# The first feed-forward's routing put into the second attention layer, and the second feed-forward's split between its attention layer and its own loop

## The chip, the cores and the metric

One core of one Trainium2 chip runs the whole program. The core has five engines with their own instruction streams, synchronised by semaphores: TensorE (PE, with its weight loads as PEld), VectorE (DVE), ScalarE (ACT), GpSimd (POOL), and SyncE (SP), which here only issues DMA. The metric is the device time of one execution in microseconds, the median of several runs.

## The reference

Two decoder layers on x of 8 x 256 x 256 (batch, sequence, width), each with three residual steps on a normalised x:

```python
x = x + _L0_attn_ref(_layernorm(x), ...)             # 16 heads, keys within 64 positions
x = x + _L0_xattn_ref(_layernorm(x), ctx, ctx, mask, ...)
x = x + _L0_ffn_ref(_layernorm(x), ...)              # first feed-forward
x = x + _L1_attn_ref(_layernorm(x), ...)             # a memory updated by gradients, in chunks of 64
x = x + _L1_xattn_ref(ctx, ctx, _layernorm(x), ...)
x = x + _L1_ffn_ref(_layernorm(x), ...)              # second feed-forward
```

The first feed-forward is a mixture of 8 experts with a fixed capacity of 2048 / 8 = 256 rows: `scores = softmax(xf @ router_w)`, the two best experts of each row, and for each of the two choices the rows of an expert, in the order of their index and up to 256 of them, go through `gelu(xe @ w1) @ w2` and come back weighted by their score. The second feed-forward runs all 8 experts and a shared one on every row: `activation = sqrt(softplus(x @ W + expert_bias))`, of which the two largest stay as the weights of the routed experts, `silu(x @ rW1 + rb1) @ rW2 + rb2` for each expert, plus the shared expert.

## The kernel before, in words

The 2048 rows lie in SBUF as `X`, 16 tiles of 128 rows, two tiles to a batch (B = 8 batches, TJ = 2). The program runs four sections one after the other. `attention_*(first=0)` does the first two attention layers as one stream of 16 batch passes g (g = 0 to 7 the window layer, g = 8 to 15 the second attention layer, on the context). `experts_*` is the first feed-forward. `memory_*` is the second layer's memory. `attention_*(first=2)` does the third attention layer (g = 16 to 23) and `ffn_*` the second feed-forward, whose first parts run inside that attention layer.

In an attention section every engine has one loop over slots s (`slots`, L354), 16 slots (the heads) to a batch. `due(first, s, offset)` (L358) says which batch has its turn for a step that lies `offset` slots behind the batch's first, so the order on every engine is written by hand, in slot numbers. Scores and their maxima are worked out 10 slots ahead. In a slot, PE does `scores` or `scores_across` (L930, L946) and `attend` (L996, L1001), DVE finds row maxima (L599), ACT does `exponentials` (L1189), POOL adds the two halves of the weights (`add_halves`, L755, one 128x256 addition per slot, 16 per batch). Once a batch, PE projects queries, keys, values and the output (`project_out`, L1015), DVE adds the residual (L626) and takes the row statistics (L300). `group_root` (L560) works out the reciprocal standard deviation of a group of batches on DVE by a chain of small operations (L568).

The first feed-forward starts when all 16 passes have ended. `norm_dve` (L270) takes mean and deviation of all 16 tiles with a square root on ACT. Then, batch by batch, DVE normalises (L1275), PE transposes by `ident` (L1293), ACT copies, PE multiplies by the router (L1304) and DVE copies the logits. After four batches, `choose` (L1347) makes the softmax and ranks each score against the seven others, two matmuls count (L1465, L1466), and `place` (L1363) turns the counts into row numbers; the other four follow. POOL then issues 32 indirect DMA (L1444), one for each tile and choice, that scatter the normalised rows with their number (`tok`, 257 wide) to `xe_rows` in DRAM. SP loads the rows back by expert, PE transposes them (L1480) and the expert matmuls begin (L1492). The weights of experts 0 and 1 (`load_weights`, L1539) are loaded before, into places of `arena`, from the moment the second attention no longer needs `arena` (`s_wt`).

In the third attention layer POOL normalises the rows of the second feed-forward (`normalise_rows`, L393, two 128x256 operations a batch) and adds its bias (L398), PE transposes (L405) into `xT_all`, and computes the logits of two batches at a time (`router_logits`, L419). Batches 6 and 7 come after the last output projection. `expert_weights` (L450) turns logits into the weights `cf`, the first 12 tiles in the attention and the last 4 (`ROUTED`) at the start of `ffn_*`, with exponential, logarithm and silu tables loaded by ACT there (L438, L448, L2132). The ffn loop then runs 9 hidden layers (`hidden`, L493) and 9 output matmuls (`expert_outputs`, L503, L505) a batch; `turn_weights_of` (L2094) transposes a batch's weights.

## Time and profile before

| | |
|---|---|
| median of 3 runs | 1815.05 us (1814.61 to 1826.84) |
| the profiled execution | 1818.71 us, span 1816.9 us |
| mean granted TensorE clock of it | 0.942 |
| busy, share of the span | PE 88%, PEld 67%, DVE 53%, ACT 38%, POOL 31% |
| second attention layer ends, first feed-forward starts | 472.94 us (last output projection) |
| first matmul of the experts | 556.03 us |
| third attention layer's last output projection | 1668.55 us |

The busy share of PE is high over the whole, but stage by stage it is not: in the page's 40 slices PE has tenths of 0 and 1 around slices 10 to 13, with the granted clock at 5 tenths beside it. So the rows further down are read by stretch. A `--windows` row is a stretch of the span with the busy time of each engine in it and, in brackets, how many instructions; PEclk is the granted clock as a share of full speed.

### The profile page before, as it was taken

The numbers are of one execution on the slowest core, as the hardware profiler recorded it, in microseconds if no ns is written. First come the engines' busy times: TensorE is split into PE (matmuls) and PEld (weight loads), VectorE is DVE, ScalarE is ACT, GpSimd is POOL, SyncE is SP. The second block draws the span as 40 slices with busy tenths as digits, with TensorE's granted clock in tenths as the row PEclk, the third lists the DMA queues.
The fourth block names the chain that finished last, engine by engine and source line by source line (L and its number), as shares of the span: only waits on it lengthen the run. The fifth ranks groups of instructions, "written<-read, shape, count | busy, mean of one in ns | idle before, by whom it ended". The sixth has DMA issues, their size and how long they took to land.

```text
span 1816.9 us, 31308 instructions
## 1 busy us (share of the span) xinstructions
PE 1597.8 (88%) x10409; PEld 1225.4 (67%) x10409; DVE 969.0 (53%) x3225; ACT 686.8 (38%) x1656; POOL 571.8 (31%) x798
## 2 busy tenths in 40 slices
PE   4898999998718999959999999999996788887899
PEld 3666665665515666648889898899885455555787
DVE  6888788787431000136534444444443477877444
ACT  2555555554301211203334333343342456443322
POOL 3665555555161011122011110120100465672100
PEclk8999999999758999969999999999997799988999
DMA  7443432234021332340000000000000332210000
GB/s 163 122 112 89 118 99 63 64 76 129 1 78 48 116 131 80 121 148 1 1 1 1 1 1 0 2 1 1 1 1 12 98 99 74 65 37 1 12 18 18
DMA packets 140177, 100.14 MB, mean 55 GB/s; under 512 B 21878, under 2 KB 133555, under 8 KB 139776
## 3 DMA queue, kind: packets, MB, share of 16 engines
q1 hardware_dynamic: 131888, 89.54, 17.7%
q0 software_dynamic: 3072, 7.45, 1.1%
q10 hardware_dynamic: 5072, 1.26, 0.6%
q8 instruction: 86, 1.41, 0.3%
q14 instruction: 59, 0.48, 0.1%
HBM read 42.11 MB, written 18.91 MB: 34 GB/s over the span
## 4 chain that ended last, share of the span: by engine, by line
PE 61%; issue 13%; POOL 10%; DVE 8%; ACT 4%; DMA 2%; SPq 1%; POOLq 0%; DVEq 0%; ACTq 0%
POOL psums L755 6%; PE bank L1492 6%; PE bank L1504 6%; PE bank L1842 4%; PE bank L1905 3%; PE bank L884 3%; PE bank L1937 3%; PE bank L503 3%; PE bank L493 3%; PE bank L1880 2%; PE bank L996 2%; PE bank L1858 2%; PE bank L930 2%; PE bank L1926 2%; PE bank L1935 2%
## 5 line engine op out<-in xcount | busy, mean ns | idle before, releaser
L755 POOL TENSOR_TENSOR psums<-arena 128x256 f32<-128x256 f32 x384 | 283.0, 744 | 261.2 <-ACT arena L1189 257.9
L1189 ACT ACTIVATE arena<-bank 128x512 f32<-128x512 f32 (+1 forms) x384 | 212.4, 562 | 292.4 <-PE bank L949 267.0
L1794 POOL TENSOR_TENSOR arena<-arena,ones 128x256 f32<-128x256 f32 x64 | 46.4, 725 | 452.6 <-ACT arena L2027 452.5
L930 PE MATMUL bank<-arena 96*128 96x256 bf16 (+1 forms) x768 | 145.8, 274 | 33.6 <-DMA arena<-k_part 14.6
L949 PE MATMUL bank<-arena 98*128 98x256 bf16 (+1 forms) x768 | 142.3, 267 | 3.6 <-ACT arena L1189 3.5
L930 PEld LDWEIGHTS bank<-arena 96*128 96x128 bf16 x768 | 57.9, 100 | 107.1 <-issue 30.5
L1842 PE MATMUL bank<-ctxs,arena 128*128 128x256 f32 (+1 forms) x512 | 120.8, 360 | 0.3 <-issue 0.2
L599 DVE CUSTOM_DVE_ANT_0 masked<-bank,kmask 128x256 bf16<-128x256 f32 x256 | 96.3, 419 | 37.0 <-PE bank L930 36.2
L1492 PE MATMUL bank<-oT,arena 128*128 128x512 f32 x256 | 113.3, 601 | 1.0 <-ACT oT L1522 1.0
L1504 PE MATMUL bank<-arena 128*128 128x256 f32 x512 | 112.6, 380 | 0.7 <-ACT arena L1529 0.7
L596 DVE TENSOR_REDUCE row_top<-bank 128x2 f32<-128x512 f32 x128 | 86.0, 685 | 44.4 <-PE bank L930 43.1
L1652 DVE TENSOR_TENSOR arena<-bank,C 128x192 f32<-128x192 f32 x128 | 45.6, 356 | 117.3 <-PE bank L1868 114.6
L1504 PEld LDWEIGHTS bank<-arena 128*128 128x128 f32 x512 | 96.6, 190 | 15.0 <-ACT arena L1529 1.5
L1529 ACT ACTIVATE arena<-bank 128x512 f32<-128x512 f32 x64 | 38.2, 598 | 172.7 <-PE bank L1492 172.7
L949 PEld LDWEIGHTS bank<-arena 98*128 98x128 bf16 x768 | 75.6, 99 | 36.8 <-ACT arena L1189 4.9
L996 PE MATMUL bank<-arena,va 128*32 128x256 f32 (+1 forms) x1536 | 99.5, 378 | 0.7 <-ACT arena L1189 0.7
L1454 POOL DMA_INDIRECT out_rows<-arena,target x32 | 31.1, 972 | 211.2 <-DVE arena L1425 206.3
L599 DVE CUSTOM_DVE_ANT_0 masked<-bank,band 128x192 bf16<-128x192 f32 x256 | 79.1, 351 | 33.1 <-PE bank L930 32.2
L1842 PEld LDWEIGHTS bank<-ctxs,arena 128*128 128x128 f32 x512 | 91.0, 194 | 7.9 <-issue 0.7
L1492 PEld LDWEIGHTS bank<-oT,arena 128*128 128x128 f32 x256 | 49.3, 193 | 60.5 <-issue 58.7
L617 DVE RECIPROCAL inverse<-bank 128x256 f32<-128x256 f32 x48 | 84.0, 1750 | 8.8 <-PE bank L1001 8.7
L518 DVE SCALAR_TENSOR_TENSOR X<-bank,cf,X 128x256 f32 (+1 forms) x128 | 56.0, 480 | 57.4 <-PE bank L503 57.1
(337 smaller groups left out, 3538.2 us busy)
## 6 DMA issues: line engine op xcount, KB each, us to landing
arena<-k_part SPq DMA_DIRECT2D x288, 64.0 KB, 2.4
arena<-q_part SPq DMA_DIRECT2D x282, 64.0 KB, 2.4
arena<-in_L_ffn_w SPq DMA_DIRECT2D x16, 1024.0 KB, 8.1
xe_rows<-arena SPq DMA_DIRECT2D x16, 257.0 KB, 4.4
arena<-xe_rows SPq DMA_DIRECT2D x16, 257.0 KB, 8.7
out_rows<-arena SPq DMA_DIRECT2D x16, 256.0 KB, 4.2
ctxs<-in_ctx SPq DMA_DIRECT2D x16, 256.0 KB, 3.1
arena<-in_L_attn_w_kv SPq DMA_DIRECT2D x2, 1024.0 KB, 4.9
```

What stands on the lines that cost most here:

```text
L518: ins = nc.vector.scalar_tensor_tensor(X[:, b * TJ + j, :], bank[3 + e % 3][:, j * D:(j + 1) * D], cf[:, b * TJ + j, e:e + 1], X[:, b * TJ ...
L596: nc.vector.reduce_max(row_top[:, i, :], src[:, 0:TJ * cols].rearrange("p (j k) -> p j k", j=TJ), AX.X).then_inc(s_mx, 1)
L599: last = nc.vector.tensor_tensor_reduce(masked[:, i % 2, j, 0:cols], src[:, j * cols:(j + 1) * cols], mask[:, j, 0:cols], 1.0, -3.0e38, AL ...
L617: nc.vector.reciprocal(inverse[:], bank[4 + f][:, S:2 * S]).then_inc(s_rc, 1)
L755: nc.gpsimd.tensor_tensor(psums[:, i % 8, :], probsT[:, i % 8, 0, :], probsT[:, i % 8, 1, :], ALU.add).then_inc(s_ps, 1)
L930: last = nc.tensor.matmul(bank[i % 2][:, j * cols:(j + 1) * cols], qS[0:STACK, g % 2, head_of(i), j * P:(j + 1) * P], kS[0:STACK, g % 2, h ...
L949: last = nc.tensor.matmul(to[:, k * cols:(k + 1) * cols], kS[0:SHIFTED, g % 2, head_of(i), k * P:(k + 1) * P], qS[0:SHIFTED, g % 2, head_o ...
L996: nc.tensor.matmul(bank[4 + f][32 * c:32 * c + 32, span(cols, k)], va[:, g % 2, k, 4 * f + c, HD * s:HD * s + 32], probsT[:, (4 * r + c) % ...
L1189: nc.scalar.activation(to, frm, ACT.Exp).then_inc(s_ex, 1)
L1492: last = nc.tensor.matmul(bank[2 + f % 2][:], w1[:, r, k, f * P:(f + 1) * P], xeT[:, k, :], start=k == 0, stop=k == DH - 1)
L1504: last = nc.tensor.matmul(bank[4 + c // 2][:, (c % 2) * D:(c % 2 + 1) * D], hT[:, f, c * P:(c + 1) * P], w2[:, r, f, :], start=f == 0, sto ...
L1842: last = nc.tensor.matmul(to[:, 0:cols], w[:, k, :], x_[:, k, S - cols:S], start=k == 0, stop=k == DH - 1)
```

## The change

**First feed-forward.** Its mean and deviation are now worked out by `group_root` for two batches at a time inside the second attention layer (groups of batches 0-1, 2-3, 4-5, 6-7, where one group of 8 tiles and one after the end stood); the chain gets a 14th operation, `shifted_mean` = -mean x rstd. ACT normalises a row tile in one operation, `Identity(scale x + bias)`, straight into `tok` (L410 now). Each of batches 0 to 5 is normalised, transposed, copied and routed in slots 44 to 50 after that batch's first slot of the second attention (z = s - 128); batches 6 and 7 come in slots z = 140 to 145, after the last output projection. The choice is made for batches 0-3, 4-5 and 6-7 (`CHOICE`) at z = 99, 130 and 144, the placing at z = 116, 140 and 145. Six of the 32 scatters go between POOL's last additions, at z = 122 to 127; 26 follow the loop, in order of the row numbers. `norm_dve`, `rank_dve`, `tokens_*` and `HALVES` go away for this step. Because `tok` lies in `arena` where the weights of expert 1 lay, these are loaded after the rows of expert 0.

**Second feed-forward.** POOL's `normalise_rows` is gone, ACT does it (the same `Identity`). Batches 0 to 3 are done inside the third attention, in slots 44 to 50 after each batch's first; batches 4 to 7 inside the ffn loop's second batch (b = 1). `ROUTED` is 8 and 8 tiles instead of 12 and 4; the second half's exponential, logarithm and the load of silu's table run in b = 2 after e = 3, its weights in b = 2 and 3.

The following pieces are the instruction order of one engine, row by row: line, operation, result and operands, size of the result, count.

POOL at the end of the second attention layer and after it. Before:

```order
L740 TENSOR_TENSOR X<-X,bo 128x512
L755 TENSOR_TENSOR psums<-arena 128x256 x28
L1444 DMA xe_rows<-arena,row 4096x257 x32
L1454 DMA out_rows<-arena,target 4096x256 x32
L1801 MEMSET arena 128x1024 x2
```

and in the changed kernel:

```order
L879 TENSOR_TENSOR X<-X,bo 128x512
L894 TENSOR_TENSOR psums<-arena 128x256 x23
L541 DMA xe_rows<-arena,row 4096x257
L894 TENSOR_TENSOR psums<-arena 128x256
L541 DMA xe_rows<-arena,row 4096x257
L894 TENSOR_TENSOR psums<-arena 128x256
...
L541 DMA xe_rows<-arena,row 4096x257 x27
L1502 DMA out_rows<-arena,target 4096x256 x32
```

The additions (L755, now L894) are those that the last slots wait for; five of the scatters now stand between the last six of them, and 27 behind.

PE at the same place, from the last slots of the second attention to the first transposes of expert rows. Before:

```order
L1001 MATMUL bank<-psums,which 32x256 x4
L1015 MATMUL bank<-Wo,oT 128x256 x4
L1293 MATMUL bank<-ident,ctxs 128x128 x4
...
L1293 MATMUL bank<-ident,ctxs 128x128 x4
L1304 MATMUL bank<-router,oT 128x8 x8
L1465 MATMUL bank<-chosen,earlier 128x128
L1466 MATMUL bank<-chosen,ones 128x128
L1480 MATMUL bank<-ident,arena 128x128 x8
```

and in the changed kernel:

```order
L422 MATMUL bank<-ident,arena 128x128 x4
L437 MATMUL bank<-router,xr 128x8 x4
L1145 MATMUL bank<-arena,va 32x256 x8
L1150 MATMUL bank<-psums,which 32x256 x4
L1166 MATMUL bank<-Wo,oT 128x256 x4
L489 MATMUL bank<-chosen,earlier 128x64
L490 MATMUL bank<-chosen,ones 128x64
L422 MATMUL bank<-ident,arena 128x128 x8
L437 MATMUL bank<-router,xr 128x8 x8
L489 MATMUL bank<-chosen,earlier 128x64
L490 MATMUL bank<-chosen,ones 128x64
L1512 MATMUL bank<-ident,arena 128x128 x8
```

Transposes and router (L1293, L1304, now L422, L437) of six batches stand ahead of the last projection (L1015, now L1166); behind it are those of two batches, and a count of two batches (64 wide).

POOL in the middle of the third attention layer, about one batch of it. Before:

```order
L740 TENSOR_TENSOR X<-X,bo 128x512
L755 TENSOR_TENSOR psums<-arena 128x256 x9
L393 TENSOR_SCALAR Wv<-X,mv,rstd 128x256 x2
L755 TENSOR_TENSOR psums<-arena 128x256 x2
L747 TENSOR_TENSOR qT<-qT,q_part 128x512
L393 TENSOR_SCALAR Wo<-X,mv,rstd 128x256 x2
L755 TENSOR_TENSOR psums<-arena 128x256 x2
```

and in the changed kernel:

```order
L879 TENSOR_TENSOR X<-X,bo 128x512
L894 TENSOR_TENSOR psums<-arena 128x256 x11
L886 TENSOR_TENSOR qT<-qT,q_part 128x512
L894 TENSOR_TENSOR psums<-arena 128x256 x2
L888 TENSOR_TENSOR q_part<-qT,q_part 128x512
L415 TENSOR_TENSOR X<-X,f_sb 128x512
L894 TENSOR_TENSOR psums<-arena 128x256 x3
```

The normalising operations (L393) have left POOL's queue, in which the slots' additions had to wait behind them.

The diff, cut to what is spoken of:

```diff
-        tok = arena[:, 0:NT * ROW].rearrange("p (t d) -> p t d", t=NT)
+        TOK = ((0, 7, 15360), (7, 14, 19456), (14, 16, 12288))
...
+        CHOICE = ((0, 4), (4, 6), (6, 8))
...
-        GROUPS = ((0, 1), (1, B), (0, B // 2), (B // 2, B), (0, 4), (4, 6), (6, 8))
-        ROOTS = {0: (2, 3), 2: (4, 5, 6)}
+        GROUPS = ((0, 1), (1, B), (0, B // 2), (B // 2, B), (0, 2), (2, 4), (4, 6), (6, 8), (0, 2), (2, 4), (4, 8))
+        GROUP_NORM = (0, 0, 1, 1, 2, 2, 2, 2, 5, 5, 5)
+        FROM = {0: 0, 1: 0, 2: B, 5: 2 * B}
+        ROOTS = {0: (2, 3, 4, 5, 6, 7), 2: (8, 9, 10)}
         LAST = B * 2 + B - 1
-        NROOT = 4 + 9
+        NROOT = 4 + 9 + 1
...
-        ROUTED = ((0, TJ * 6), (TJ * 6, NT))
+        ROUTED = ((0, TJ * 4), (TJ * 4, NT))
...
+        TOKENS = {0: (B * H, 6), 2: (0, 4)}
+        ROOTED = ((5, 5, 6, 6, 7, 7, 8, 8), (9, 9, 10, 10, 11, 11, 11, 11))
+
+        def rows_of(k, t):
+
+            return xf[t // TJ % 2][:, t % TJ, :] if k else tok(t)[:, 0:D]
+
+        def normalise_rows(act, k, b):
+
+            act.wait_ge(s_gr, NROOT * ROOTED[k][b])
+            if k:
+                wait_past(act, t_T, B + b - 1)
+            elif b == 7:
+                act.wait_ge(s_zd, 16 * 16)
+                act.wait_ge(s_oz, 16 * 16)
+            for t in range(TJ * b, TJ * b + TJ):
+                nc.scalar.activation(rows_of(k, t), X[:, t, :], ACT.Identity, bias=shifted_mean[:, t:t + 1],
+                                     scale=rstd[:, t:t + 1]).then_inc(t_n, 1)
...
+        def scatter(pool, t, c):
+
+            nc.gpsimd.indirect_dma_start(out=xe_rows[:, :], out_offset=bass.IndirectOffsetOnAxis(ap=row[:, c, t:t + 1], axis=0),
+                                         in_=tok(t), in_offset=None, bounds_check=TOPK * E * CAP - 1,
+                                         oob_is_err=False).then_inc(s_scat, 16)
...
+                rlink(nc.vector.scalar_tensor_tensor, shifted_mean[:, lo:hi], mv[:, lo:hi, 0], -1.0, r, ALU.mult, ALU.mult)
...
+                    for part, at_ in enumerate((99, 101, 102, 103, 109)):
+                        if z == at_:
+                            choose(dve, 0, part)
+                    if z == 115:
...
+                    if z == 140:
+                        copy_counts(dve, 1, bank[7])
+                        for part in range(3):
+                            place(dve, 1, part)
+                    if z in (142, 143):
+                        copy_logits(dve, 0, z - 136, bank[2 + z % 2])
+                    if z == 144:
+                        for part in range(5):
+                            choose(dve, 2, part)
+                    if z == 145:
+                        copy_counts(dve, 2, bank[4])
+                        for part in range(3):
+                            place(dve, 2, part)
...
-                    for p in range(4):
-                        for i in range(2):
-                            if s == (76, 90, 107, 140)[p] + 2 * i:
-                                normalise_rows(pool, 2 * p + i)
-                            if s == (82, 96, 113, 144)[p] + 2 * i:
-                                add_expert_bias(pool, 2 * p + i)
+                    for b in range(4):
+                        if s == H * b + 48:
+                            add_expert_bias(pool, b)
+                else:
+                    if s == B * H + 122:
+                        pool.wait_ge(s_zd, 16 * 16)
+                        pool.wait_ge(s_tid, len(TOK))
+                        pool.wait_ge(s_row, 1)
+                    if B * H + 122 <= s < B * H + 128:
+                        i = s - B * H - 122
+                        scatter(pool, i // TOPK, i % TOPK)
...
+                    if s == lo + H * b + 47:
+                        if b == 0 and not first:
+                            pe.wait_ge(s_small, 16 * SMALL)
+                        pe.wait_ge(s_kc, DH * (min(base + s // H + 2, base + STREAM[first] - 1) + 1))
+                        if b >= 4:
+                            pe.wait_ge(s_res, B + 2 + b)
+                        row_transposes(pe, first // 2, b, bank[6])
+                    if s == lo + H * b + 49:
+                        pe.wait_ge(s_shc, HEADS * (base + s // H) + 2 if s // H < STREAM[first] else HEADS * 2 * B)
+                        router_logits(pe, first // 2, b, bank[7])
...
+                    if s == lo + H * b + 44:
+                        normalise_rows(act, first // 2, b)
+                    if s == lo + H * b + 48:
+                        keep_rows_transposed(act, first // 2, b, bank[6])
...
+            for u, (lo, hi) in enumerate(CHOICE):
+                if u:
+                    pool.wait_ge(s_row, u + 1)
+                for i in range(TJ * lo * TOPK if u else 6, TJ * hi * TOPK):
+                    scatter(pool, i // TOPK, i % TOPK)
...
-            for r in range(2):
-                load_weights(r, r)
+            load_weights(0, 0)
             sp.wait_ge(s_scat, 16 * TOPK * NT)
-            for r in range(2):
-                load_rows(r, r)
+            load_rows(0, 0)
+            load_weights(1, 1)
+            load_rows(1, 1)
...
-            copy_logits(dve, 3)
-            centred_logits(dve, 1)
             accumulate(dve, 0, 7)
-            one_more(dve, 1)
             accumulate(dve, 0, 8)
-            dve.wait_ge(f_xb, 2)
-            for e in range(E + 1):
-                accumulate(dve, 1, e)
-                if e < ROUTE_PARTS // 2:
-                    expert_weights(dve, 1, 2 * e)
-                    expert_weights(dve, 1, 2 * e + 1)
-            with dve.Fori(2, B) as b:
+            for b in range(1, 4):
+                dve.wait_ge(f_xb, b + 1)
+                for e in range(E + 1):
+                    accumulate(dve, b, e)
+                    if b == 2 and e == 0:
+                        copy_logits(dve, 1, 4, bank[6][:, S:], 4)
+                        centred_logits(dve, 1)
+                    if b == 2 and e == 3:
+                        one_more(dve, 1)
+                    if b == 2 and e >= 5:
+                        expert_weights(dve, 1, e - 5)
+                    if b == 3 and e < 4:
+                        expert_weights(dve, 1, e + 4)
+            with dve.Fori(4, B) as b:
...
+                    if b == 1 and e in (2, 4, 6, 8):
+                        pe.wait_ge(s_cfs, 1 + e // 8)
+                        router_logits(pe, 1, 3 + e // 2, bank[6][:, S + TJ * E * (e // 2 - 1):])
+                    if b == 1 and e in (0, 2, 4, 6):
+                        if e:
+                            pe.wait_ge(t_k, B + 3 + e // 2)
+                        row_transposes(pe, 1, 4 + e // 2, bank[7])
...
-            keep_rows_transposed(act, 6, bank[7])
-            keep_rows_transposed(act, 7, bank[6])
             silu(act, 0, E)
             keep_weights(act, 0)
-            exp_of_logits(act, 1)
-            log_of_sum(act, 1)
-            nc.scalar.activation(tiny[:], ident[:, 0:1], ACT.Silu)
-            with act.Fori(1, B) as b:
+            for b in (4, 5):
+                normalise_rows(act, 1, b)
+            for b in range(1, 3):
+                for e in range(E + 1):
+                    silu(act, b, e)
+                    if b == 1 and e in (1, 3, 5, 7):
+                        keep_rows_transposed(act, 1, 4 + e // 2, bank[7])
+                        if e < 4:
+                            normalise_rows(act, 1, 6 + e // 2)
+                    if b == 2 and e == 3:
+                        exp_of_logits(act, 1)
+                        log_of_sum(act, 1)
+                        nc.scalar.activation(tiny[:], ident[:, 0:1], ACT.Silu)
+                    if e == 7:
+                        keep_weights(act, b)
+            with act.Fori(3, B) as b:
...
+            for b in range(4, B):
+                add_expert_bias(pool, b)
```

## Rows read from the trace of the kernel before

**Rows 1.** The page's chain that ended last, by engine:

```profile
PE 61%; issue 13%; POOL 10%; DVE 8%; ACT 4%; DMA 2%; SPq 1%; POOLq 0%; DVEq 0%; ACTq 0%
```

**Rows 2.** Windows around the first feed-forward: stretch, length, busy by engine, granted clock:

```profile
core 0: us, PE busy (x) PEld busy (x) DVE busy (x) ACT busy (x) POOL busy (x), PEclk, DMA share, GB/s
260.99:290.06 29.07, 26.45 (x224) 16.73 (x224) 26.94 (x105) 15.46 (x32) 15.55 (x19) 1.00 0.27 68
400.59:428.22 27.63, 26.53 (x224) 16.81 (x224) 21.60 (x84) 15.24 (x32) 15.68 (x19) 1.00 0.23 57
428.22:454.69 26.47, 21.87 (x192) 11.88 (x193) 19.87 (x80) 11.14 (x22) 11.77 (x17) 0.93 0.56 185
472.94:506.57 33.63, 23.55 (x108) 22.21 (x108) 20.12 (x85) 10.80 (x20) 0.00 (x1) 0.58 0.00 0
506.57:556.03 49.46, 3.17 (x12) 2.53 (x13) 9.95 (x35) 2.33 (x4) 32.08 (x32) 0.50 0.28 97
```

**Rows 3.** Timeline of POOL, first and last of 32 scatters: start, length:

```profile
506.57 1.22 POOL L1444 DMA_INDIRECT xe_rows<-arena,row  x1 [36.72 <-issue]
...
547.12 0.97 POOL L1444 DMA_INDIRECT xe_rows<-arena,row  x1 [0.30 <-issue]
```

**Rows 4.** Timeline of DVE after the last output projection:

```profile
474.97 0.69 DVE L626 TENSOR_TENSOR X<-X,bank 128x512 f32<-128x512 f32 x1 [2.09 <-PE bank L1015]
...
478.91 0.17 DVE L285 TENSOR_SCALAR newton<-newton 128x16 f32<-128x16 f32 x1
...
491.65 0.22 DVE L1352 TENSOR_REDUCE top<-logits 128x8 f32<-128x64 f32 x1
...
496.84 0.30 DVE L1360 TENSOR_SCALAR chosen<-rank 128x64 f32<-128x64 f32 x2
...
500.90 0.28 DVE L1370 COPY total<-bank 128x128 f32<-128x128 f32 x1
...
505.27 0.18 DVE L1390 CAST row<-slot 128x16 uint32<-128x16 f32 x1
```

**Rows 5.** Timeline of PE in the same stretch:

```profile
472.94 1.99 PE L1015 MATMUL bank<-Wo,oT 128*128 128x256 f32 x8 [2.33 <-DVE oT L620]
...
483.78 1.09 PE L1293 MATMUL bank<-ident,ctxs 128*128 128x128 f32 x4
484.66 1.72 PE L1304 MATMUL bank<-router,oT 128*128 128x8 f32 x8
```

**Rows 6.** Lines by form, ACT, 1440 to 1640 us (count, busy, mean ns):

```profile
L1149 ACT ACTIVATE qT<-bank,bq 128x256 f32<-128x256 f32 x12 | 5.0, 473 | 0.0
```

**Rows 7.** Timeline of PE in the third attention layer, transposes and router:

```profile
1598.91 0.66 PE L405 MATMUL bank<-ident,Wv 128*128 128x128 f32 x4
...
1605.94 1.95 PE L419 MATMUL bank<-f_router,arena 128*128 128x8 f32 x16
```

**Rows 8.** One line's instructions, POOL's additions: ns min/median/max:

```profile
L755 POOL TENSOR_TENSOR psums<-arena x384: 714/726/1159, 46.3 to 1659.7; 128x256 f32<-128x256 f32 x192
```

**Rows 9.** Waits, 235 to 455 us: total, times, longest:

```profile
PE bank L946 <- DMA arena<-shift_rows: 2.7, 2, 2.2
```

**Rows 10.** Windows: third attention, three or two output projections apart, and ffn start:

```profile
1420.00:1440.00 20.00, 12.86 (x66) 8.15 (x66) 11.73 (x23) 7.84 (x16) 7.42 (x7) 0.74 0.47 121
1469.28:1548.08 78.80, 69.83 (x625) 44.98 (x625) 62.93 (x106) 46.08 (x95) 46.79 (x57) 1.00 0.34 88
1548.08:1612.10 64.02, 56.43 (x464) 38.55 (x465) 48.08 (x94) 32.72 (x66) 45.67 (x50) 0.92 0.27 64
1612.10:1668.55 56.45, 43.66 (x352) 25.40 (x350) 43.66 (x91) 24.44 (x44) 26.49 (x33) 0.85 0.02 4
1668.55:1714.54 45.99, 39.40 (x169) 33.10 (x170) 25.03 (x86) 13.18 (x25) 7.29 (x6) 0.89 0.02 7
```

**Rows 11.** Lines of POOL, 1440 to 1690 us:

```profile
L393 POOL TENSOR_SCALAR Wo<-X,mv,rstd 128x256 f32<-128x256 f32 x8 | 10.2, 1278 | 0.0
```

**Rows 12.** Timeline of ACT and of PE at the start of ffn:

```profile
1689.56 1.28 ACT L438 ACT_TABLE_LOAD   x1
...
1706.38 0.38 PE L2094 MATMUL bank<-ident,cf 128*8 128x128 f32 x2 [2.07 <-DVE cf L487]
```

More of the change, by code:

```diff
@@ L381, in step @@
             dve.wait_ge(s_rt, steps[0])
[L383 to L384 removed]
+        ROUTED = ((0, TJ * 4), (TJ * 4, NT))
         ROUTE_PARTS = 8
[L386 to L394 removed]
+        EXPS = len(CHOICE)
@@ new lines, in row_transposes, with keep_rows_transposed, router_logits @@
+            last.then_inc(t_T, 1)
+        def keep_rows_transposed(act, k, b, frm):
+            act.wait_ge(t_T, B * k + b + 1)
+            if not k:
+                wait_past(act, s_lg, b - 1)
+            nc.scalar.copy(xT_all[:, :, b * S:(b + 1) * S] if k else xr[:, b % 2], frm[:].rearrange("p (k s) -> p k s", k=DH)).then_inc(t_k, 1)
+        def router_logits(pe, k, b, to):
+            pe.wait_ge(t_k, B * k + b + 1)
+            for j in range(TJ):
+                for m in range(DH):
+                    rows = xT_all[:, m, b * S + j * P:b * S + (j + 1) * P] if k else xr[:, b % 2, m, j * P:(j + 1) * P]
+                    last = nc.tensor.matmul(to[:, j * E:(j + 1) * E], rows, (f_router if k else router)[:, m, :],
+                                            start=m == 0, stop=m == DH - 1)
@@ new lines, in exp_of_choice, with count_choice @@
+        def exp_of_choice(act, u):
+            lo, hi = (TJ * b for b in CHOICE[u])
+            act.wait_ge(s_ctr, u + 1)
+            nc.scalar.activation(expv[:, lo:hi], logits[:, lo:hi], ACT.Exp).then_inc(s_re, 1)
+        def count_choice(pe, u, to):
+            n_ = TOPK * TJ * (CHOICE[u][1] - CHOICE[u][0]) * E
+            pe.wait_ge(s_ch, TOPK * (u + 1))
+            flat = chosen[u][:].rearrange("p c t e -> p (c t e)")
+            nc.tensor.matmul(to[:, 0:n_], earlier[:], flat, start=True, stop=True)
+            nc.tensor.matmul(to[:, n_:2 * n_], ones[:], flat, start=True, stop=True).then_inc(s_pp, 1)
```

409 lines of the change are left out of this document (175 added, 234 removed).

## The prediction, made before the changed kernel was run

> **What bounds the kernel now.** I read the page's chain of waits first. PE carries 61% of it, POOL 10% and "issue" 13% [rows 1]: an engine with 31% busy time and a category of pure waiting hold almost a quarter. A share over the whole span cannot be priced, so I then read windows, cut at the output projections, and there the stretches differ.
>
> In a batch of the second attention layer PE is busy 26.53 of 27.63 us at full clock, DVE 21.60, ACT 15.24, POOL 15.68 [rows 2]. PE is the bound, and any PE work put there is paid for. From the last output projection to the first expert matmul (472.94 to 556.03, 83.1 us) no engine is full: the first 33.6 us are a chain that hops between DVE, ACT and PE at a clock of 0.58, and in the next 49.5 us PE works 3.17 us, while POOL issues 32 scatters in a row [rows 2]. From the first to the last of these it is 547.12 - 506.57 = 40.55 us, 1.31 us apiece [rows 3]. So this stretch is set by one queue that starts late, because the row numbers are ready late (505.27 for the first half) [rows 4].
>
> In the third attention layer the first three batches take 26.27 us each (78.80 / 3) at full clock, the next two 32.0 each with PE busy 28.2, and the last two 28.2 each with PE busy 21.8 [rows 10]. The difference is what stands in POOL's queue: the normalising operations of 1.28 us [rows 11], ahead of the additions of 0.73 [rows 8] that every slot needs. From the last projection there to the end of the ffn's first batches, 45.99 us, PE idles 45.99 - 39.40 = 6.6 us [rows 10].
>
> **First feed-forward, what goes.** I follow the new chain from the same last projection at 472.94, so that a later projection is booked apart as delay. The residual ends at 475.66 [rows 4]. Statistics of two tiles, aggregation of four and fourteen operations of 0.17 us, about 0.2 with their gaps [rows 4], end near 479.9. ACT normalises; I take 0.47 a tile from its operation of the same form and size [rows 6], so 480.8 for the first batch. PE transposes two batches at half clock, 1.09 each, and routes them, 1.72 each [rows 5]; with ACT's copy between them the last logits are there at about 486.6. The choice took 5.5 us for eight tiles (491.65 to 497.14) and the placing 4.6 (500.90 to 505.45) [rows 4]; for four tiles the widest operations halve and the chain of additions is four shorter, so 8.4 with the count: the row numbers are there at 495.0. POOL started 1.3 us after them before [rows 3, 4]; eight scatters remain, and the last starts 7 x 1.31 = 9.2 later: 505.5 instead of 547.1. **Gain 41.6.** A second limit is close behind: 27 scatters queue after POOL's last addition, which is over before PE's wait of 2.33 us ends ahead of the projection, so by 470.6 [rows 5]; 26 x 1.31 later is 504.7. What follows the last scatter stays. The weights of expert 1 now load behind the rows of expert 0, and are wanted a whole expert later; the matmuls of expert 0 cover them, and without that cover the price would be one load.
>
> **First feed-forward, what is paid in the second attention.**
> - PE: transposes 0.66 and half of 1.95 for the router [rows 7], 1.64 a batch. Five of the six batches lie where PE is the bound: 8.2 (bounds 0, if gaps take them, to 9.8).
> - Root chains: the interval with an 8-tile root in it is 29.07 - 27.63 = 1.44 longer [rows 2], as the row maxima queue behind it. Three lie in the stream, 1.3 each: 3.9 (0 to 4.3).
> - Choice and placing of batches 0 to 3 on DVE: 10.1 us by the above, in an interval where DVE has 26.47 - 19.87 = 6.6 free [rows 2]. I take 2 (0 to 10). The choice of batches 4 and 5 falls into the last slots, where DVE has little else.
> - POOL: five scatters stand between the last additions, 5 x 1.31 = 6.5, of which the gaps between the additions take some: 5.2 (0 to 6.5). Behind each waits the `attend` of the last heads, and behind that the last projection.
> - ACT: twelve normalisings of 0.47 and six copies, with 12 us free a batch [rows 2]: 1 (0 to 3). The writing of the row numbers into `tok` and the extra operation of each root: 0.3.
> - SP: only expert 0's weights load in the last batches, half the bytes. There PE waited 2.7 us for rows that a load delayed [rows 9], at a clock of 0.93 [rows 2]: -2.5 (-3 to 0).
>
> The sum is a **delay of 18.1** (bounds near 8 and 30), so the first feed-forward's move brings 23.5.
>
> **Third attention.** The seven intervals are 78.80 + 64.02 + 56.45 = 199.3 [rows 10]. Without POOL's operations I expect 26.3 for the first; 27.9 (26.3 and 1.64 of PE) for the next four, two of which hold a root of 1.2; and 45.5 for the last two, that is their PE work of 43.7 less the two batches' router work of 3.3 [rows 7], and some 5 of waiting that stays. That is 185.8: **gain 13.5** (5 if POOL's operations hid behind other waits, 18 if all waiting goes).
>
> **Start of ffn.** PE's 6.6 of idle time [rows 10] go; two more batches of router work come, 3.3; and in b = 2 ACT does three table loads of 1.28 and two small operations, 4.5 in a row [rows 12], while PE has two hidden layers in hand and then waits about 2.1, as it waited 2.07 in the similar place before [rows 12]. **Gain 1.2** (-4 to 6).
>
> Total 41.6 - 18.1 + 13.5 + 1.2 = 38.2. The profiled execution took 1818.71, 3.7 above the median of the runs: 1780.5 from the one, 1776.9 from the other. I forecast **1778**.
>
> **The skill against the rows.** The window shows PE busy 26.53 of 27.63, and its weight loads 16.81 [rows 2]. The Trainium skill, "Perfetto Trace Analysis", section "Identifying the Most-Contended Engine", says that the matmul row is no measure of headroom and that the weight loads' share is one; by it PE has room, and the 8.2 would be near nothing. I keep 8.2, since nothing in the row but PE comes within 6 us of the interval's length. The row of POOL's additions shows 0.73 as a rule and 1.16 at most [rows 8]: some are held up by 0.43. The same skill, "SBUF — State Buffer", section "Who interferes with whom", says that a VectorE operation with two inputs in SBUF contends with a GpSimd one that reads SBUF. That speaks against this change, which puts such small operations beside POOL's additions; both are rivals below.
>
> **The rivals.**
> 1. *DVE takes over as the bound of the second attention.* About 75 small operations (three roots of 14, the choice and placing) go into it. If each loses 0.43 to a POOL addition, the most that one of these shows [rows 8], that is 32 more on DVE, which has some 6 a batch free; I take half of the 35 that it then lacks: 1778 + 18 = 1796. For it: in the interval with the root DVE is busy 26.94 of 29.07 [rows 2]. Against: the median addition is not delayed. Chance 0.17.
> 2. *PE has room.* The transposes and logits fall into gaps, the delay is 5 or 6 (the scatters alone): 1778 - 12.5 = 1765.5. For it: weight loads at 61% of the window. Chance 0.12.
> 3. *The third attention does not gain.* ACT and DVE waits stand where POOL's did: 1778 + 13.5 = 1791.5. For it: the last two intervals have PE busy only 21.8 of 28.2, with POOL at 13.2 [rows 10], so something else waits there too. Chance 0.09.
> 4. *Slower than before: the granted clock falls in the attention layers.* The added waits break up PE's stream. At 0.74, as a stretch with PE busy 12.86 of 20 shows [rows 10], 26.53 becomes 35.9 in each of five batches (+46) and 23.3 becomes 31.5 in seven of the third layer (+25 over the planned intervals): 1778 + 71 = 1849. It decides from a clock of about 0.83 (26.53 / 0.83 = 32.0, +27, and +12 in the third layer, which is the whole gain). Against: the clock is 1.00 in every full batch shown. Chance 0.05.
>
> **How the numbers follow.** The forecast itself has 0.57. Its own range, by the bounds of the delay and of the third attention, is 1762 to 1793. The range 1756 to 1800 takes in rivals 2 and 3 and most of 1, and leaves out rival 4 and the tails. A measurement of this kernel tells a change from none at about 1%, 18 us, so "faster" means below 1797: nearly all of the forecast and of rivals 2 and 3, half of rival 1: 0.86. Within 1%: 0.10, the rest of rival 1 and the tails. Slower: 0.04.
>
> **What would show it.** In the changed kernel's windows: the stretch from the last projection of the second attention to the first expert matmul at about 41.5 us instead of 83.1; eight scatters behind the last row numbers, with no gap; the last projection about 18 later, at 491; batches of the second attention 1.6 to 3 longer with PE still at full clock; the third attention's seven intervals at 186 in all, with no interval above 30; and one PE wait of about 2 in ffn beside three table loads. The prediction is wrong if an interval of the second attention exceeds 32 (rivals 1 or 4, told apart by the granted clock), or if POOL's additions at the end of it wait for scatters longer than 1.3 each.

## The result, and the profile after

The changed kernel takes 1805.07 us (median of 5 runs, 1803.29 to 1808.8) against 1815.05: a ratio of 0.9941, 95% interval 0.992 to 0.9962. It is shorter by 0.6%, within the 1% that the prediction counts as no change, far from the forecast 1778 and outside the range of 1756 to 1800. The profiled execution took 1808.8 with a span of 1807.1, beside 1818.71 and 1816.9 before.

The page's chain that ended last, by engine, answers to [rows 1]:

```profile
PE 54%; issue 20%; POOL 16%; DVE 5%; ACT 2%; DMA 1%; SPq 0%; POOLq 0%; DVEq 0%; ACTq 0%
```

PE's share fell from 61 to 54%, that of "issue" (time in which an engine waited for nothing that the profile shows) rose from 13 to 20%, and POOL's from 10 to 16%. The chain does not say what these shares cost. (In the page before, the low slices of PE are the 11th and the 12th, with 7 and 1 tenths at a clock of 7 and 5.) The span, cut at the output projections as in [rows 2] and [rows 10], tells where time was won and lost. The column "as predicted" puts the prediction's gains and delays on the rows of before; the last column is an experiment told below.

| stretch, us | before | after | as predicted | e5 |
|---|---|---|---|---|
| start to the projection ahead of the first routed batch | 317.69 | 316.27 | 317.7 | 316.33 |
| the last six batches of the second attention | 155.25 | 193.58 | 173.4 | 171.25 |
| last projection to first expert matmul | 83.09 | 42.54 | 41.5 | 42.38 |
| experts, memory, start of the third attention | 913.24 | 918.47 | 913.2 | 918.38 |
| seven intervals of the third attention | 199.27 | 193.42 | 185.8 | 182.96 |
| from the last projection there to the end | 148.35 | 142.82 | 147.2 | 141.10 |
| span | 1816.9 | 1807.1 | 1778.8 | 1772.4 |

The serial stretch (the third row) is what was forecast, to about one microsecond. Nearly all that it gave is lost again in the second attention layer. Windows of the changed kernel (columns as in [rows 2]): four batches of that layer, then its last two, the stretch behind it, and two intervals of the third layer.

```profile
316.27:350.27 34.00, 30.50 (x233) 19.48 (x237) 26.66 (x103) 16.80 (x35) 15.62 (x19) 0.90 0.30 73
350.27:383.78 33.51, 30.50 (x233) 19.34 (x237) 21.67 (x85) 17.04 (x35) 15.74 (x19) 0.90 0.22 57
383.78:417.98 34.20, 30.49 (x232) 19.25 (x236) 26.76 (x103) 16.91 (x35) 15.60 (x19) 0.90 0.22 56
417.98:450.11 32.13, 29.13 (x232) 18.69 (x237) 21.93 (x87) 17.40 (x36) 15.74 (x19) 0.95 0.19 47
450.11:486.02 35.91, 26.85 (x204) 14.54 (x208) 27.06 (x111) 12.70 (x25) 12.06 (x17) 0.86 0.20 65
486.02:509.85 23.83, 16.65 (x147) 8.85 (x149) 13.55 (x41) 7.45 (x15) 15.54 (x19) 0.86 0.12 40
509.85:543.46 33.61, 10.62 (x40) 9.15 (x40) 15.90 (x75) 4.96 (x9) 22.63 (x24) 0.55 0.23 80
...
1530.23:1561.58 31.35, 27.42 (x221) 17.81 (x221) 21.92 (x37) 17.16 (x35) 16.92 (x20) 0.89 0.28 71
...
1621.69:1643.00 21.31, 17.52 (x177) 9.59 (x177) 19.33 (x35) 11.81 (x23) 11.39 (x16) 1.00 0.08 21
```

A batch that took 27.63 us at a clock of 1.00 now takes 32 to 34 at 0.90 to 0.95. No engine is fuller for it: PE is busy 30.5 of 34, and part of that 30.5 is slow clock. So the question is what stops PE. The waits of PE by line (total, times, longest), in the second attention and in the third:

```profile
PE bank L437 <- ACT xr L429: 11.3, 6, 2.2
PE bank L437 <- ACT arena L429: 9.9, 4, 2.6
```

L437 is the router, L429 ScalarE's copy of the transposed rows. There are ten waits, one for each batch that is routed in an attention layer. One of them in full, PE and ACT from the changed kernel's timeline:

```profile
403.17 0.66 PE L422 MATMUL bank<-ident,arena 128*128 128x128 f32 x4
...
404.52 0.60 ACT L1359 ACTIVATE arena<-bank 128x512 f32<-128x512 f32 x1 [0.93 <-PE bank L1095]
...
405.53 0.36 ACT L1350 CAST shift_rows<-bank 8x256 bf16<-8x256 f32 x1
...
405.91 0.65 ACTq L1352 DMA_DIRECT2D arena<-shift_rows  x1
...
406.66 0.58 ACT L429 COPY xr<-bank 128x512 f32<-128x512 f32 x1 [0.78 <-ACT shift_rows L1350]
...
407.39 1.56 PE L437 MATMUL bank<-router,xr 128*128 128x8 f32 x8 [2.22 <-ACT xr L429]
```

The transposes (L422) are through at 403.8. ScalarE copies them at 406.66, because in its own order the slot's exponentials, the cast of the shift rows and the issue of their DMA come first. PE's next instruction in its order is the router, so PE stands for 2.22 us, and all scores and `attend` steps stand behind it. What that does to the clock stands in windows of 2 us from there:

```profile
404.00:406.00 2.00, 1.17 (x9) 0.51 (x6) 1.92 (x8) 1.36 (x3) 0.80 (x2) 1.00 0.41 101
406.00:408.00 2.00, 0.61 (x5) 0.64 (x5) 1.64 (x7) 1.08 (x2) 1.65 (x2) 0.92 0.41 100
408.00:410.00 2.00, 2.00 (x10) 1.36 (x10) 0.57 (x3) 0.00 (x0) 0.55 (x1) 0.50 0.27 67
410.00:412.00 2.00, 2.00 (x22) 0.91 (x24) 0.29 (x3) 0.60 (x1) 0.73 (x1) 0.50 0.45 109
412.00:414.00 2.00, 1.78 (x16) 0.67 (x9) 0.46 (x3) 0.00 (x0) 0.00 (x0) 0.50 0.27 64
414.00:416.00 2.00, 2.00 (x13) 1.26 (x12) 1.30 (x7) 1.13 (x3) 0.93 (x2) 0.87 0.42 103
```

Behind the wait the granted clock is 0.50, the 1.2 GHz level, for some 6 us, in which PE is busy nearly all the time at half speed: some 3 us more. By this estimate a wait of 2.2 costs about 5. The experiment e5, told below, bears it out: the four full batches are 3.3 to 5.3 longer here than there.

One more loss lies where nothing was changed. The memory section is 4.9 us longer (PE's first matmul there to its first of the third attention: 802.64 to 1408.07, before 806.03 to 1406.52). VectorE's timeline shows two stops, this one and another at 1168.51, at the first instruction of the loop's body, behind each of the loop's two jumps back:

```profile
1022.97 0.74 DVE L1671 TENSOR_SCALAR xn<-X,mv,rstd 128x256 f32 x2 [2.96 <-issue]
```

One of the instruction queues carries 71 packets by the page, and 59 before:

```profile
q14 instruction: 71, 0.58, 0.1%
```

The wait is put down to "issue": nothing that the trace shows was waited for. But two of these packets lie in the 3.4 us around the first stop (1019.9 to 1023.3), and in the kernel before none passes from 1010 to 1180:

```profile
q14 instruction: 2, 0.02, 1.7%
```

### The profile page after: what moved, and what is told of

Read it like the earlier page. It is cut to its first block, busy times and chain, and to the rows that moved or that the text cites. A ratio compares the mean times of both kernels' runs of the same rounds, so it can differ in the third digit from the quotient of the medians.

```text
span 1807.1 us, 31231 instructions
## 1 busy us (share of the span) xinstructions
PE 1598.5 (88%) x10381; PEld 1220.8 (68%) x10413; DVE 982.1 (54%) x3297; ACT 694.7 (38%) x1677; POOL 552.8 (31%) x782
## 4 chain that ended last, share of the span: by engine, by line
PE 54%; issue 20%; POOL 16%; DVE 5%; ACT 2%; DMA 1%; SPq 0%; POOLq 0%; DVEq 0%; ACTq 0%
POOL psums L894 12%; PE bank L1524 6%; PE bank L1536 6%; PE bank L1867 4%; PE bank L613 3%; PE bank L603 3%; PE bank L1930 3%; PE bank L1962 3%; PE bank L1905 2%; PE bank L1883 2%; PE bank L1960 2%; PE bank L1951 2%; PE bank L1903 2%; POOL q_part L888 2%; PE bank L1972 1%
## 5 line engine op out<-in xcount | busy, mean ns | idle before, releaser
L894 POOL TENSOR_TENSOR psums<-arena 128x256 f32<-128x256 f32 x384 | 283.7, 745 | 304.2 <-ACT arena L1359 301.0
L728 DVE RECIPROCAL inverse<-bank 128x256 f32<-128x256 f32 x48 | 84.0, 1751 | 4.7 <-PE bank L1150 4.6
L628 DVE SCALAR_TENSOR_TENSOR X<-bank,cf,X 128x256 f32<-128x256 f32 (+1 forms) x128 | 56.0, 479 | 52.5 <-PE bank L613 51.6
```

The source lines that it names most:

```text
L628: ins = nc.vector.scalar_tensor_tensor(X[:, b * TJ + j, :], bank[3 + e % 3][:, j * D:(j + 1) * D], cf[:, b * TJ + j, e:e + 1], X[:, b * TJ ...
L728: nc.vector.reciprocal(inverse[:], bank[4 + f][:, S:2 * S]).then_inc(s_rc, 1)
L894: nc.gpsimd.tensor_tensor(psums[:, i % 8, :], probsT[:, i % 8, 0, :], probsT[:, i % 8, 1, :], ALU.add).then_inc(s_ps, 1)
```

## The experiments

Theory W: the waits of PE for ScalarE's copy, and the clock behind them, are the loss in the attention layers. Its rivals: L, the added instructions themselves (load); C, a clock that falls for another reason. Theory F, for the memory section: VectorE's loop is fetched again when it lies badly among its instructions. Each experiment edits the changed kernel.

**e1: the copy first in ScalarE's slot.**

```diff
             for s in slots(first):
+                lo, count = TOKENS[first]
+                for b in range(count):
+                    if s == lo + H * b + 48:
+                        keep_rows_transposed(act, first // 2, b, bank[6])
                 if 0 <= s < H * STREAM[first]:
                     exponentials(base + s // H, s % H)
...
-                    if s == lo + H * b + 48:
-                        keep_rows_transposed(act, first // 2, b, bank[6])
```

> Theory W: in each routed batch of an attention layer TensorE stands at the router's matmuls until ScalarE has copied the transposes, because that copy queues behind the slot's exponentials, the shift rows' cast and the issue of their DMA (waits of 2.2 to 2.6 us in the changed kernel, ten of them), and the granted clock is 0.5 for some 6 us behind each wait. Here ScalarE makes that copy first in its slot, nothing else is changed. W expects the waits under 0.7 us, the full batches of the second attention at 29 to 30 us instead of 32.1 to 35.9, those of the third at 27.5 to 29.5 instead of 28.9 to 31.4, the clock near 1.0 in both, and 20 to 35 us less in all (about 1775). Rival L (load): the longer batches come from the added TensorE and VectorE instructions themselves; then the batches change by less than 1 us each and the time by less than 6. Rival C: the clock falls for another reason; then the waits shorten but the clock stays near 0.90, and some 12 us are gained.

Measured: 1783.43 us (1777.92 to 1788.61), ratio to before 0.9808, interval 0.9767 to 0.9849; 22 less than the changed kernel by moving ten copies to the head of their slot in one queue. A batch of the second attention and one of the third, by windows:

```profile
373.89:403.51 29.62, 27.73 (x237) 18.04 (x237) 27.18 (x103) 17.03 (x35) 15.61 (x19) 1.00 0.26 64
...
1537.66:1568.82 31.16, 27.57 (x220) 17.70 (x220) 25.46 (x55) 16.98 (x35) 17.16 (x20) 0.89 0.25 57
```

And the waits left at the router in the second attention:

```profile
PE bank L437 <- ACT shift_rows L1350: 3.4, 5, 0.8
```

In the four full batches of the second attention W holds as forecast (29.04 to 29.62, clock 1.00), and L and C fall there. In the third it missed: 29.6 to 31.2 with the clock still at 0.89 to 0.94. The router now waits for another thing, the cast of the shift rows, since its logits go to the PSUM bank which that cast reads; 0.8 us each in the second attention, and 1.35 to 1.67 in each of the third's four routed batches.

**e2: the copy one slot later.** `s == lo + H * b + 48` becomes `+ 49` for ScalarE's copy.

> The opposite dose: ScalarE makes the copy one slot later than in the changed kernel. W expects each of the ten waits longer by 0.7 to 1.5 us and a time longer by 8 to 20 us. L expects no change beyond 4 us.

Measured: 1818.39, one run. The dose was too small: the six waits of the second attention sum to 13.8 instead of 11.3, 0.4 each, and that layer's six batches take 193.9 instead of 193.6. Most of the 13 us more lies in other stretches, where one run tells little. In the third the four waits sum to 12.1 instead of 9.9, and the seven intervals take 194.3 instead of 193.4. This run supports neither side.

**e4: the wait filled.**

```diff
+                        for _ in range(10):
+                            nc.tensor.matmul(bank[7][:], identb[:], kmaskT[:].rearrange("p k q -> p (k q)"), start=True, stop=True)
                         router_logits(pe, first // 2, b, bank[7])
```

> The wait stays, but TensorE is kept busy in it: ten matmuls of 512 columns, whose results nobody uses (0.22 us each at full clock), stand ahead of each router step. If the clock falls because TensorE stood idle there (W), the granted clock stays near 1.0 in the full batches of the second attention, these shorten by 1.5 to 3 us, and the time by 8 to 25 us, although 2.2 us of work were added to each of 10 batches. If the clock has another cause (C), it stays at 0.90 and the time grows by 0 to 10 us. L expects it to grow by 10 to 22 us, all of the added work.

Measured: 1798.93, one run: 6 less than the changed kernel, a little under the 8 to 25 that W expected. The batch that answers to the third row of the changed kernel's windows:

```profile
380.40:412.08 31.68, 29.80 (x246) 19.02 (x246) 26.78 (x103) 16.91 (x35) 15.61 (x19) 1.00 0.25 62
```

With ten useless matmuls more, the batch is 2.5 us shorter and the clock is 1.00, as in the three other full batches. (The fifth batch is not mended: 38.00 instead of 35.91, at a clock of 0.82.) That separates the two parts of the loss: the clock falls because PE stood idle, and not because of the moved work, which is all still there; L, which expected more time, falls.

**e3: as e1, all scatters behind POOL's last addition.** The six calls of `scatter` in the loop are left out, and the first range behind it starts at 0 instead of 6.

> As e1_copy_first, and all 32 scatters stand behind POOL's last addition, none between the last six. The prediction booked 5.2 us of delay for the five scatters between the additions, and had the queue of 26 or 27 scatters within 1 us of the chain of row numbers. If so, the stretch before the last output projection is 4 to 6 us shorter than in e1_copy_first and the one behind it 4 to 7 us longer, so that both take the same time within 3 us. If POOL's queue has slack behind the loop, this one is faster by 3 to 5 us.

Measured: 1782.32 (1777.55 to 1785.08), ratio 0.98, interval 0.9764 to 0.9836: the same time as e1. Both sizes were smaller than expected: the last batch 20.77 instead of 22.30, the stretch from the last projection to the first expert matmul 43.71 instead of 42.60. The scatters do hold PE up: in e1 it waits for POOL's last additions,

```profile
PE bank L1150 <- POOL psums L894: 3.2, 1, 3.2
```

and here it does not. But the batch is only 1.5 shorter, not the 5.2 that were booked. What takes their place in that batch, whose 20.8 are still 2.5 more than before, stands in VectorE's timeline of this run:

```profile
490.14 0.42 DVE L469 TENSOR_TENSOR ties<-score 128x256 bf16<-128x256 f32 x1
490.60 1.76 DVE L728 RECIPROCAL inverse<-bank 128x256 f32<-128x256 f32 x1
```

The choice of batches 4 and 5 (L469 is its second comparison) stands in the queue ahead of the last heads' normalising (L728), whose input PE had ready near 489.5. That is 1.1 us; together with a wait of PE of 0.82 for the copy of batch 5 it makes up most of the 2.5; I did not run it apart.

This run also says something against W as it stands. In two of the four full batches of the second attention, where its code is that of e1, the same waits of 0.8 us were followed by a fall of the clock (31.24 and 30.67 us at 0.95 and 0.94, against 29.62 and 29.15 at 1.00). So a wait of one length is sometimes paid twice and sometimes once.

**e5: as e1, and the logits go to the bank that the transposes left.**

```diff
-                        pe.wait_ge(s_shc, HEADS * (base + s // H) + 2 if s // H < STREAM[first] else HEADS * 2 * B)
-                        router_logits(pe, first // 2, b, bank[7])
+                        router_logits(pe, first // 2, b, bank[6])
...
-                        copy_logits(dve, first // 2, b, bank[7])
+                        copy_logits(dve, first // 2, b, bank[6])
```

The waits of the next users of both banks are moved with it.

> As e1_copy_first (ScalarE copies the transposes first in its slot), and the router's logits go to the PSUM bank that the transposes just left instead of the bank out of which ScalarE copies the shift rows, so that TensorE need not wait for that copy. In e1_copy_first the wait that was left there was 0.8 us in each routed batch of the second attention at a clock of 1.00, and 1.35 to 1.67 us in the third, at a clock of 0.89 to 0.94. Theory W expects the router's waits near 0 (under 0.4), the second attention's full batches shorter by 0.5 to 0.9, the third's batches at 27.5 to 29.3 instead of 29.6 to 31.2 with the clock at 1.00, and 8 to 14 us less than e1_copy_first (about 1772). Rival L, that the rest of the longer batches is the added work: less than 3 us from e1_copy_first. A third case is that the wait moves to the next step on TensorE that needs either bank; then the same total wait shows at another line.

Measured: 1775.28 (1772.09 to 1780.71), ratio 0.9772, interval 0.974 to 0.9804, 8 less than e1, though the ranges of the two overlap. A batch of the second layer without a root chain, and one of the third with one:

```profile
345.27:373.66 28.39, 27.35 (x232) 18.21 (x236) 21.98 (x85) 16.80 (x35) 15.68 (x19) 1.00 0.27 67
1533.08:1561.37 28.29, 24.57 (x220) 16.34 (x220) 25.24 (x55) 16.74 (x35) 17.07 (x20) 1.00 0.27 63
```

The clock is 1.00 in both, the seven intervals of the third layer take 182.96 instead of 193.42, and the last column of the table at the top comes within a few microseconds of the predicted one in each row but the two at which the prediction missed for other reasons. That the waits for ScalarE's copy and the clock behind them were the loss is shown for the second attention: the router's waits are gone from its full batches, the clock is 1.00, and 22.3 us of the 38.3 lost there have come back.

In the third layer the expectation's third case came true, the wait that moves. The router hardly waits there, but the next step on PE that needs the bank does, until VectorE has copied the logits out of it; in the third attention of e5:

```profile
PE bank L1129 <- DVE logits L443: 5.6, 4, 1.4
```

In e1 the router's four waits summed to 6.1. So about as much waiting is left as in e1, at another place, and what e5 gained there (182.96 against 191.14) is the clock, which now stays at 1.00 in the four routed batches. Why 1.4 us leave it there and 1.35 to 1.67 in e1 did not stays open. In e3, with e1's wait, this layer took 184.33, so the gain of e5 over e1 in it is not much larger than the spread between two runs.

**e7 and e8: the changed kernel with 40 and with 70 empty VectorE instructions** ahead of the experts, where VectorE is idle:

```diff
+            for i in range(70):
+                nc.vector.memset(pad[:, i:i + 1], 0.0)
             experts_dve(dve, 2)
```

> The changed kernel with 40 empty VectorE instructions (memsets of one column) where VectorE is idle, ahead of the first feed-forward's experts. In the changed kernel the memory section, whose code the change does not touch, is 4.9 us longer than before: VectorE stands 2.8 to 3.0 us at the first instruction of its loop after each of the two jumps back, waiting for nothing that the trace shows, and 12 more packets pass on its instruction queue. 
Measured: with 40 both stops are there (2.80 and 2.75) and 72 packets; with 70 neither is, and the page's line, 62 packets where 59 were expected, is

```profile
q14 instruction: 62, 0.51, 0.1%
```

The stretch from the last projection of the second attention to the first of the third is 960.69 with 40 and 956.73 with 70 (961.01 in the changed kernel). The whole times, 1805.03 and 1808.33, are single runs and do not tell 4 us apart. F is borne out: the same code at another place has neither stops nor most of the additional packets. The other runs agree: e1 to e5, which leave the loop where the change put it, all have both stops and 71 packets. That blocks of 128 set the place was a guess which two shifts cannot settle.

**e6: e5 and the 70 empty instructions.**

> Both causes mended in one kernel: the copy first in ScalarE's slot and the logits in the other bank (e5_router_free, 1775.28), and 70 empty VectorE instructions that put the memory loop at another place (e8_70_more took both stops away and the stretch from the last output projection of the second attention to the first of the third from 961.0 to 956.7). If the two are independent, 4 to 5 us less than e5_router_free: 1770 to 1771, with 62 packets on VectorE's instruction queue and no stop at the loop's first instruction. If the stops were hidden behind something else, the same time as e5_router_free within 2 us.

Measured: 1769.07 (1765.57 to 1772.87), ratio 0.974, interval 0.9714 to 0.9765, no stop in the memory loop, 62 packets: 6 less than e5, a little more than forecast. The intervals of the two ratios overlap, but the stretch from the last projection of the second attention to the first of the third tells them apart: 954.84 against 960.76. It beats both kernels, by 48 us and 36 us in the medians.

## Why the prediction was wrong

**The step that failed** is the ACT line of what is paid in the second attention: "twelve normalisings of 0.47 and six copies, with 12 us free a batch [rows 2]: 1 (0 to 3)". It priced ScalarE's work by its busy time. The copies are on a path: PE transposes, ScalarE copies, PE routes, with only two slots of PE's work in between, and PE takes its instructions in order. What had to be asked was what stands ahead of the copy in ScalarE's queue (0.60 of exponentials, 0.36 of cast, 0.65 of DMA issue) and how much PE has in hand meanwhile. The six waits sum to 11.3, with the clock behind them on top; with them and the smaller wait behind them mended (e5) the layer is 22.3 shorter. So the term put at 1 was worth some 22, and the delay came out at 36.9 (the last projection at 509.85 instead of 472.94), not 18.1: more than the 33.9 to which even the upper bounds of all its terms add up. The same step is missing in the third attention, where four batches wait likewise: 5.9 gained, not 13.5.

**The same wait stood in the kernel before**, in the third attention, and the prediction read that stretch wrongly. It put the longer intervals there down to POOL's queue. But from 1548 to 1669 us no wait of PE is put down to POOL, and the largest by line is

```profile
PE bank L405 <- ACT arena L410: 6.3, 3, 2.3
```

There the transposes of a second batch wait until ScalarE has copied those of the first, and the clock falls behind that wait too:

```profile
1570.00:1572.00 2.00, 1.59 (x8) 1.18 (x8) 1.93 (x4) 0.86 (x2) 2.00 (x4) 0.64 0.30 76
1572.00:1574.00 2.00, 2.00 (x22) 0.88 (x24) 0.57 (x1) 1.07 (x2) 1.60 (x3) 0.50 0.22 52
```

The change put a step of this kind into ten batches. Its price, 2.3 us and a clock of 0.50 behind it, could have been read ahead of the run.

**The clock.** Rival 4 named the right mechanism, waits that break up PE's stream and lower the granted clock, and gave it 0.05 because the clock was 1.00 in every full batch shown; but full batches of the third layer lie in the stretch at 0.92 [rows 10]. It was taken as a mishap of its own at 0.74; here it came with waits of 2.2 us, and the mean was 0.90. The rival's time is added up wrongly besides: seven intervals of 31.5 are 35 over the planned 185.8, not 25. Nor can the 35 in rival 1 be worked out from the numbers beside it. The text said that an interval above 32 would mean rival 1 or 4, told apart by the clock: the windows above show which.

**Terms that were mis-sized but of no great weight.** With the waits gone, a batch of the second attention is 0.76 longer for its router work (28.39 against 27.63), not 1.64, and one of the third 1.39 (27.66 against 26.27). PE's records of that work are 1.6 a batch in both, so in the second attention about half of it came on top, and what rival 2 says holds in part. The Trainium skill, "Perfetto Trace Analysis", section "Identifying the Most-Contended Engine", would judge PE's room by its weight loads, 18.21 of 28.39 here; the trace agrees with it halfway. A root chain costs 0.55 (28.94 against 28.39), not 1.3. Leaving the scatters out from between the additions gave 1.5, not 5.2. Against these stands the choice on VectorE: the fifth batch is 5.7 longer in e5 (32.17 against 26.47), of which the router and a root explain 1.3. The wait of 2.7 for a load [rows 9] is gone from it, as the SP term forecast; if that gave back its 2.7, the choice and placing of batches 0 to 3 cost about 7, not 2, and PE's waits for row maxima there sum to 5.2. The sixth batch is 5.7 longer too (23.98 against 18.25), at a clock of 0.79, with the scatters, the choice of batches 4 and 5 and the last copy in it. The sum in e5 is 16.0 against the predicted 18.1: right in size, by errors that cancel.

**Right:** the serial stretch (42.5 against 41.5), for the reasons given: the row numbers of the last two batches at 533.7, 23.9 us behind the projection where 22.1 was forecast, then eight scatters 1.28 apart with POOL's queue just drained ahead of them, as two rows of POOL's timeline show:

```profile
534.52 0.97 POOL L541 DMA_INDIRECT xe_rows<-arena,row  x1 [1.73 <-DVE row L525]
...
543.46 0.97 POOL L541 DMA_INDIRECT xe_rows<-arena,row  x1 [0.30 <-issue]
```

Loading expert 1's weights later cost nothing that shows. Rival 3 is half right: in the changed kernel waits for ScalarE did stand in the third attention, and 7.6 of the 13.5 did not come. With the router's waits moved and the clock up (e5) the layer gains 16.3 (199.27 to 182.96). That this is near the planned 13.5 is luck in part, since the reason given for it, POOL, has no wait of PE to show; what moving POOL's work was worth, apart from the copies and the routing of two batches that left the layer with it, no run shows. Rival 1, VectorE slowed by POOL's additions, is not seen: a batch of the second attention without a root has VectorE busy 21.98 us with 85 operations in e5, before 21.60 with 84, and POOL's additions take 0.740 us in the mean in the changed kernel, 0.739 before.

**The start of ffn** gained 5.5, not 1.2. The table loads made PE wait 2.4, as expected (2.1). Of the 6.6 us of idle time before, 3.4 were waits for POOL's normalising of the last two batches, the one place where PE did wait for it. What was left out is the clock: before, 46 us there ran at 0.89 [rows 10], about 5 us of lost work; after, the first 41.7 us run full:

```profile
1664.28:1706.00 41.72, 41.72 (x219) 37.27 (x220) 22.03 (x67) 15.42 (x33) 5.06 (x4) 1.00 0.04 14
```

**The memory section** was not in the prediction at all: 4.9 us of loss where no line was changed.

## What to carry to other kernels

When a chain that crosses engines (transpose, copy, matmul) is put into an in-order stream, price its latency and not its busy time: list what stands ahead of each link in that engine's queue, and count what the waiting engine has in hand until then. On TensorE a wait can be paid twice: waits of 2.2 us here were followed by a clock granted at half, waits of 0.8 to 1.7 sometimes. Order the copy first in its slot, give its user a bank that nobody else is reading, and look at where the wait goes. In the kernel before, read which engine PE's waits name, and not which queue is long. After any change in instruction count look at loops that were not touched, for stops at the first instruction of their body.

## What the runs showed of the hardware

A single wait of 2.2 us on TensorE in a stream that was full before was followed by 6 us at a granted clock of 0.50; with the same wait filled by useless matmuls the clock stayed at 1.00, and the batch was shorter although it did more work. The length of one wait does not settle it: behind waits of 0.8 us the clock stayed at 1.00 in four full batches of e1 and fell in two of four in e3, and waits of 1.4 left it at 1.00 in e5, where 1.35 to 1.67 in e1 did not.

A loop on VectorE was free of stops in one place, and further on in its program stood 2.8 to 3.0 us after each jump back, with about five more packets on an instruction queue for each (72 and 62 in all in e7 and e8), two of them within the first stop; 70 more instructions ahead of it cured that, 40 did not. The Trainium skill, "Runtime: NRT & Kernel Launch", section "Instruction fetch mechanics", says that a jump whose target is no longer among the pages held must fetch it before the engine goes on. The trace agrees, with those packets and stops beside each other.
